# First attention of a two-layer tower: rotary halves rotated two heads at once and moved by transfers, with a new order on the sync queue and on VectorE

## The chip, the cores and the metric

The kernel runs as one program on the 8 cores of one Trainium2 chip, two cores to a batch row of 512 tokens; both compute the first layer for the whole row, and each its half of the second. The metric is the device time of the slowest core in microseconds. Times in the profile are from one profiled execution, read on core 4, which ended last.

## What is computed

The reference is a tower: a bucket bias, attention, a quantised feed-forward, a second attention and a second feed-forward. Only the first attention is touched. Cut to it:

```python
q = rmsnorm(x @ wq_a.T, q_norm_w) @ wq_b.T            # 16 heads of 128 + 64
q_nope, q_pe = q[..., :128], q[..., 128:]
kv = x @ wkv_a.T
kv_c, k_pe = kv[..., :128], kv[..., 128:]
rot = concat([-x2, x1])                               # of the halves x1, x2 of the 64
q_pe, k_pe = q_pe * cos + rot(q_pe) * sin, k_pe * cos + rot(k_pe) * sin
k_nope, v = split(rmsnorm(kv_c, kv_norm_w) @ wkv_b.T)
scores = (q_nope @ k_nope.T + q_pe @ k_pe.T) * 192 ** -0.5, causal
out = softmax(scores) @ v @ wo.T
```

## The kernel before

A core holds 512 tokens, in 4 tiles of 128, and loops over the 16 heads. Every engine has its own hand-written list of steps and meets the others at semaphores. Float32 products are made of parts: a high part (`QNH`, `PTH`, `OTH`, `VOH`) written by ScalarE and a low part (`QNL`, `PTL`, `OTL`, `VOL`), the rest, written by VectorE or GpSimd.

One head `h` on TensorE: score tile 2 (`scores(h, u, 2)`), the product with the values of the head before (`values`), the widest score tile (`scores(h, u, 3)`, a product of `QNH` 512 wide), `turn` 1 (transposes of the probabilities `PR`), the next head's query (`query_latent`), half the output projection, `turn` 2, a rope half (`query_rope`), the other half of the projection, `turn` 3, and score tiles 0 and 1 of the next head. In the text T is the end of the widest score tile. VectorE follows with the row maxima (`tile_max`, `NMX`), reciprocals, and the low parts; ScalarE with exp, the high parts and, from head 4 on, `sum_act`: absolute sums of second-layer weights (`WVO`), three to a head, the first of them ahead of the high part of turned tile 3. GpSimd normalises the probabilities, splits the weights of head h + 2 (`WH`, `WL`) and, from head 7 on, multiplies three pieces of feed-forward weights a head by the scale rows `SW`; VectorE rounds them one head later (`weight_round`). In heads 0 to 5 VectorE takes maxima of five such pieces a head (`weight_peak`), in head 6 the scales (`weight_scales`). `weight_dve(eng, h, j)` is the j-th of these steps.

Rope: two heads (a pair) and half the tokens make one half `j`, computed in head j - 3. Its 128 rows are rotated by VectorE in groups of 32, `QPF` gets the result, and the high and low parts go to `QPS`, each head's in 64 rows.

SP issues all loads in order. `ring_load` fills a ring of three buffers `FW` and waits for `fw_used`, counted when a piece has been used; `sum_load` fills `WVO`. What SP does under its number h happens while the engines are in head h - 1. The lines are from `head_pieces`, `ring_load` and `head_sums`, with `PEAKS` 5, `SCALE_AT` 6, `RING` 3, `SUM_AT` 4 and `SUMS_A_HEAD` 3; `head_muls` gives three pieces a head from head 7 on:

```python
            if 1 <= h <= SCALE_AT:
                return range(PEAKS * (h - 1), PEAKS * h)
            return head_muls(h - 1)
...
                eng.wait_ge(fw_used, i - RING + 1)
...
            return range(max(0, SUMS_A_HEAD * (h - SUM_AT)), max(0, min(SUMS, SUMS_A_HEAD * (h + 1 - SUM_AT))))
```

## Time and profile before

| | us |
|---|---|
| three runs | 531.91, 534.2, 535.67 (median 534.2) |
| the profiled execution | 531.6 |
| its span on core 4, the slowest | 529.8 |
| spans of the eight cores | 516.2 to 529.8 |
| busy on core 4: TensorE, VectorE, ScalarE, GpSimd | 468.8, 369.3, 256.6, 194.9 |
| heads of the first attention, between their widest score tiles | 104.14 to 328.55 |

Between the span and the execution's own time lie 1.8 us, start and end. The busy times are averages over stages with different limits, so they say where to look and no more. In a timeline an engine's row gives the start, the length and, in brackets, how long it had stood idle and what released it. For SP the issue of a transfer is shown, not its flight; how long a transfer took to land is in the lists of transfers.

### The profile page before, as it was taken

The numbers are of one execution on the slowest core, as the hardware profiler recorded it, in microseconds if no ns is written. First come the engines' busy times: TensorE is split into PE (matmuls) and PEld (weight loads), VectorE is DVE, ScalarE is ACT, GpSimd is POOL, SyncE is SP. The second block draws the span as 40 slices with busy tenths as digits, with TensorE's granted clock in tenths as the row PEclk, the third lists the DMA queues.
The fourth block names the chain that finished last, engine by engine and source line by source line (L and its number), as shares of the span: only waits on it lengthen the run. The fifth ranks groups of instructions, "written<-read, shape, count | busy, mean of one in ns | idle before, by whom it ended". The sixth has DMA issues, their size and how long they took to land.

```text
span 529.8 us, 7908 instructions; the slowest of 8 cores (516.2 to 529.8 us)
## 1 busy us (share of the span) xinstructions
PE 468.8 (88%) x2740; PEld 341.9 (65%) x2740; DVE 369.3 (70%) x787; ACT 256.6 (48%) x582; POOL 194.9 (37%) x252
## 2 busy tenths in 40 slices
PE   3799988679999889799999999789898969999896
PEld 1345455557777677678778888545444448999473
DVE  5995422878888887888788856677576767885353
ACT  3254355244445555554655555323323578885153
POOL 0011124043442435567565664673333402330111
PEclk9989999879999999998888888878789999998999
DMA  7962584244545658366434443483000004551001
GB/s 216 274 183 57 150 244 127 76 110 114 128 110 140 164 149 217 98 172 144 117 109 148 115 136 100 169 241 116 0 0 1 1 1 159 160 163 38 0 1 40
DMA packets 36406, 62.10 MB, mean 117 GB/s; under 512 B 3984, under 2 KB 17296, under 8 KB 36112
## 3 DMA queue, kind: packets, MB, share of 16 engines
q1 hardware_dynamic: 36224, 61.35, 40.5%
q10 hardware_dynamic: 144, 0.26, 0.3%
q8 instruction: 22, 0.36, 0.3%
q14 instruction: 16, 0.13, 0.1%
HBM read 57.90 MB, written 3.70 MB: 116 GB/s over the span
## 4 chain that ended last, share of the span: by engine, by line
PE 49%; DVE 24%; ACT 11%; DMA 6%; issue 3%; POOL 3%; SPq 2%; PEldq 1%; POOLq 0%; ACTq 0%; PEld 0%; DVEq 0%
PE PS L1229 6%; PE PS L1231 5%; PE PS L1230 5%; DVE QPF L1065 4%; DVE QPS L1074 4%; PE PS L2089 4%; PE PS L624 3%; PE PS L650 3%; DVE NMX L1081 3%; DMA wqk_scr<-WQKE 3%; PE PS L1556 3%; ACT PR L1183 2%; PE PS L1755 2%; PE PS L1781 2%; PE PS L1756 2%
## 5 line engine op out<-in xcount | busy, mean ns | idle before, releaser
L1031 POOL TENSOR_SCALAR PR<-PR,RSUM 128x128 f32<-128x128 f32 (+1 forms) x64 | 35.0, 555 | 92.7 <-DVE RSUM L1087 92.5
L1183 ACT ACTIVATE PR<-PS,NMX 128x128 f32<-128x128 f32 (+1 forms) x64 | 33.5, 526 | 55.8 <-DVE NMX L1081 55.6
L856 POOL TENSOR_TENSOR FW<-FW,SW 128x704 f32<-128x704 f32 (+1 forms) x27 | 44.6, 1678 | 5.4 <-DMA SW<-scale_scr 4.8
L1229 PE MATMUL PS<-OPS,QNH 128*128 128x128 f32 (+1 forms) x64 | 26.6, 415 | 13.6 <-ACT PR L1183 9.4
L1172 ACT ACTIVATE PTH<-PS 128x256 fp32r<-128x256 f32 (+2 forms) x48 | 23.5, 490 | 27.5 <-PE PS L1288 27.5
L948 POOL TENSOR_SCALAR GW<-GW,WSC 128x1024 f32<-128x1024 f32 x16 | 18.6, 1164 | 46.6 <-DMA GW<-in_c_fc 28.3
L1095 DVE TENSOR_TENSOR PTL<-PS,PTH 128x256 fp32r<-128x256 f32 (+2 forms) x48 | 26.5, 552 | 8.6 <-ACT PTH L1172 8.1
L2089 PE MATMUL PS<-VB,PT 128*128 128x33 f32 x256 | 30.1, 273 | 0.8 <-DVE RS L1936 0.8
L2089 PEld LDWEIGHTS PS<-VB,PT 128*128 128x128 f32 x256 | 29.8, 192 | 1.3 <-issue 1.2
L1081 DVE TENSOR_REDUCE NMX<-PS 128x1 f32<-128x128 f32 (+1 forms) x64 | 29.3, 478 | 0.6 <-PE PS L1276 0.5
L1229 PE MATMUL PS<-VOH,OTH 128*128 128x512 f32 x64 | 27.1, 424 | 1.6 <-DVE OTL L1103 1.6
L1065 DVE TENSOR_TENSOR QPF<-PS,TRIG 32x256 f32<-32x256 f32 x64 | 26.9, 420 | 2.0
L795 ACT ACTIVATE WVO<-WVO 128x512 f32<-128x512 f32 x32 | 20.0, 626 | 16.4 <-DMA WVO<-in_c_projT 8.3
L609 PE MATMUL PS<-WKV,WQN 128*128 128x128 f32 x96 | 15.3, 299 | 13.9 <-DMA WOT<-in_woT 9.1
L1231 PE MATMUL PS<-VOH,OTL 128*128 128x512 f32 x64 | 26.5, 414 | 0.0
L1288 PE MATMUL PS<-CST,PR 128*128 128x128 f32 x144 | 25.5, 289 | 1.1 <-DVE PTL L1095 0.9
L1230 PE MATMUL PS<-VOL,OTH 128*128 128x512 f32 x64 | 26.4, 412 | 0.0
L1229 PE MATMUL PS<-PTH,OPS 128*128 128x256 f32 (+1 forms) x66 | 22.5, 341 | 3.6 <-DVE PTL L1095 3.6
L1087 DVE RECIPROCAL RSUM<-SUM 128x1 f32<-128x1 f32 x64 | 8.8, 156 | 23.4 <-ACT PR L1183 23.2
L624 PE MATMUL PS<-MSK,TAB 128*32 128x512 bf16 x384 | 23.8, 386 | 0.9 <-DVE MSK L497 0.9
L609 PEld LDWEIGHTS PS<-WKV,WQN 128*128 128x128 f32 x96 | 12.9, 205 | 17.4 <-DMA WOT<-in_woT 9.1
L1229 PE MATMUL PS<-OPS,WH 128*128 128x512 f32 x48 | 22.0, 457 | 2.1 <-DVE OTL L1103 2.1
(252 smaller groups left out, 1416.3 us busy)
## 6 DMA issues: line engine op xcount, KB each, us to landing
FW<-in_w_gate_up SPq DMA_DIRECT2D x22, 256.0 KB, 3.1
FW<-in_w1T SPq DMA_DIRECT2D x16, 352.0 KB, 3.4
WOT<-in_woT SPq DMA_DIRECT2D x16, 256.0 KB, 5.0
WVO<-in_c_fc SPq DMA_DIRECT2D x16, 256.0 KB, 5.3
WVO<-in_c_projT SPq DMA_DIRECT2D x16, 256.0 KB, 4.7
GW<-in_c_fc SPq DMA_DIRECT2D x8, 512.0 KB, 3.9
GW<-in_c_projT SPq DMA_DIRECT2D x8, 512.0 KB, 3.7
SW<-scale_scr SPq DMA_DIRECT2D x2, 1664.0 KB, 9.2
```

What stands on the lines that cost most here:

```text
L609: mm = eng.matmul(PS[:, QK_BANK, k * P:(k + 1) * P], WQN[:, u, k * P:(k + 1) * P], WKV[:, u, 0, :], start=True, stop=True)
L624: mm = eng.matmul(PS[32 * r:32 * r + 32, n % 2, :], TAB[:, part, q, :], MSK[:, q, r * S:(r + 1) * S], start=(q == 0 and part == 0), stop=( ...
L856: eng.tensor_tensor(w, w, piece_rows(i)[0], ALU.mult).then_inc(fw_mul, 1)
L1031: eng.tensor_scalar(PR[:, i, 0:(i + 1) * P], PR[:, i, 0:(i + 1) * P], RSUM[:, u, i:i + 1], 1.0, ALU.mult, ALU.mult).then_inc(pn_ready, 1)
L1065: eng.tensor_tensor(QPF[other:other + ROPE // 2, :], rope_psum(j)[r:r + ROPE // 2, :], TRIG[r:r + ROPE // 2, 1, q], ALU.mult).then_inc(qp_ ...
L1081: eng.tensor_reduce(NMX[:, u, i:i + 1], PS[:, bank, col:col + (i + 1) * P], AX, ALU.max, negate=True)\
L1095: eng.tensor_tensor(PTL[:, 0:i + 1, i * P:(i + 1) * P], PS[:, PTB, col:col + (i + 1) * P].rearrange("p (k q) -> p k q", q=P), PTH[:, 0:i + ...
L1183: eng.activation(PR[:, i, 0:(i + 1) * P], PS[:, bank, col:col + (i + 1) * P], ACT.Exp, bias=NMX[:, u, i:i + 1], accum_out=SUM[:, u, i:i + ...
L1229: eng.matmul(out, lhs[0], rhs[0], start=start, stop=False, skip_group_check=skip)
L1230: eng.matmul(out, lhs[0], rhs[1], start=False, stop=False, skip_group_check=skip)
L1231: return eng.matmul(out, lhs[1], rhs[0], start=False, stop=stop, skip_group_check=skip)
L2089: mm = eng.matmul(PS[:, 6 + m % 2, r * (HD + 1):(r + 1) * (HD + 1)], PT1[:, m % 3, r, c * P:(c + 1) * P], VB[:, c, hp, :], start=(c == 0), ...
```

## The change

Rope halves are stored so that the two heads' first quarters and second quarters lie together: the columns of `wpe` and the signs of `TRIG` are rearranged on the host, and VectorE makes two rotations of 64 rows where it made four of 32. ScalarE then writes one high part `QPH` of 128 rows (it wrote two of 64 into `QPS`), VectorE one low part in place in `QPF` (it wrote two of 64 into `QPS`). SP carries both to `QPS` with eight transfers of 32 rows by 256 (`rope_move`). Scores wait for these (`rope_ready`). `PR` is packed, without effect on the instructions.

In VectorE's list of a head the low part of the rope stands one head later, behind `tile_max` 3; the weight steps 0, 1, 2 stand later too. On SP the next head's weights come one round earlier, the move stands behind the first four of five pieces, or the first of three, and the sum loads stand last, behind `weight_sync`, which has the transfers of the scales.

```diff
-    c[:, C_ROPEQ + S:C_ALL] = np.concatenate([sin, -sin] * 2, 1).T
+    c[:, C_ROPEQ + S:C_ALL] = np.concatenate([sin, sin, -sin, -sin], 1).T
     k = np.concatenate([cos, cos, -sin, sin], 1).reshape(TT, P, 2 * ROPE)
...
 
         def weight_sync(eng, h):
 
-            for i in head_pieces(h):
-                ring_load(eng, i)
-            for i in head_sums(h - 1):
-                sum_load(eng, i)
             scr = [scale_scr[r:r + 1, c0:c1].rearrange("o (p t) -> (o p) t", p=P)
                    for r in range(2) for c0, c1 in ((0, ROWS1), (ROWS1, ROWS1 + ROWS2))]
             if h == SCALE_AT + 1:
...
+            QPF = sb("QPF", [P, 2, HALF], F32R, ar)
+            QPH = sb("QPH", [P, 2, HALF], F32R, ar)
 
...
-        HALF_AHEAD, ROTATIONS = 3, 5
+        HALF_AHEAD, ROTATIONS, MOVES = 3, 3, 8
...
-        def rope_stack(j, e):
+        def probs(i):
+
+            return PR[:, i * (i + 1) // 2 * P:(i + 1) * (i + 2) // 2 * P]
+
+        def rope_move(eng, j):
 
             p, i = divmod(j, 2)
-            return QPS[:, 2 * (p % 2) + e, i * HALF:(i + 1) * HALF]
-
-        def rows_of(e):
-
-            return slice(e * ROPE, (e + 1) * ROPE)
+            eng.wait_ge(qp_low, j + 1)
+            if p >= 2:
+                eng.wait_ge(s_ps, 3 * (2 * p - 2))
+            for y, part in enumerate((QPH, QPF)):
+                for e in range(2):
+                    for x in range(2):
+                        to, r = y * ROPE + x * ROPE // 2, x * ROPE + e * ROPE // 2
+                        eng.dma_start(QPS[to:to + ROPE // 2, 2 * (p % 2) + e, i * HALF:(i + 1) * HALF].bitcast(F32),
+                                      part[r:r + ROPE // 2, j % 2, :].bitcast(F32)).then_inc(qp_moved[i], 16)
+
+        def rope_ready(eng, j):
+
+            eng.wait_ge(qp_moved[j % 2], 16 * MOVES * (j // 2 + 1))
 
         def out_part(part):
...
         def a_sync(eng):
-            for h in range(NH):
-                if h == 2:
-                    for u in range(2):
-                        eng.wait_ge(wqk_out[u], 16 * (NH // 2))
-                if h >= 2:
-
-                    eng.wait_ge(wl_ready, h - 1)
-                    head_weights(eng, h % 2, h)
+            for i in range(RING):
+                ring_load(eng, i)
+            eng.wait_ge(rl_ready, 1)
+            rope_weights(eng, 2)
+            for j in range(HALF_AHEAD - 1):
+                rope_move(eng, j)
+            for u in range(2):
+                eng.wait_ge(wqk_out[u], 16 * (NH // 2))
+            for h in range(1, NH):
+                if h + 1 < NH:
+
+                    eng.wait_ge(wl_ready, h)
+                    head_weights(eng, (h + 1) % 2, h + 1)
                 if h % 2 == 0 and h // 2 + 2 < PAIRS:
                     eng.wait_ge(rl_ready, h // 2 + 1)
                     rope_weights(eng, h // 2 + 2)
+                pieces = [i for i in head_pieces(h) if i >= RING]
+                ahead = 4 if len(pieces) == PEAKS else 1
+                for i in pieces[:ahead]:
+                    ring_load(eng, i)
+                if h + 1 < HALVES:
+                    rope_move(eng, h + 1)
+                for i in pieces[ahead:]:
+                    ring_load(eng, i)
                 weight_sync(eng, h)
+                for i in head_sums(h - 1):
+                    sum_load(eng, i)
+            for i in head_pieces(NH):
+                ring_load(eng, i)
+            for i in head_sums(NH - 1):
+                sum_load(eng, i)
             weight_sync(eng, NH)
...
             def rope(j):
 
                 q = slice((j % 2) * HALF, (j % 2 + 1) * HALF)
+                full = QPF[:, j % 2, :].bitcast(F32)
                 eng.wait_ge(qp_ps, j + 1)
                 if j:
-
-                    eng.wait_ge(qp_ready, 2 * j)
+                    eng.wait_ge(qp_sum, j)
+                if j >= 2:
+                    rope_ready(eng, j - 2)
                 eng.tensor_tensor(QPC[:, :], rope_psum(j), TRIG[:, 0, q], ALU.mult).then_inc(qp_prod, 1)
-                for r in range(0, P, ROPE // 2):
-                    other = r ^ (ROPE // 2)
-                    eng.tensor_tensor(QPF[other:other + ROPE // 2, :], rope_psum(j)[r:r + ROPE // 2, :],
-                                      TRIG[r:r + ROPE // 2, 1, q], ALU.mult).then_inc(qp_prod, 1)
+                for r in (0, ROPE):
+                    eng.tensor_tensor(full[ROPE - r:2 * ROPE - r, :], rope_psum(j)[r:r + ROPE, :],
+                                      TRIG[r:r + ROPE, 1, q], ALU.mult).then_inc(qp_prod, 1)
                 eng.wait_ge(qp_prod, ROTATIONS * (j + 1))
-                eng.tensor_tensor(QPF[:, :], QPF[:, :], QPC[:, :], ALU.add).then_inc(qp_sum, 1)
+                eng.tensor_tensor(full, full, QPC[:, :], ALU.add).then_inc(qp_sum, 1)
 
             def rope_low(j):
 
-                eng.wait_ge(qp_hi, 2 * j + 2)
-                for e in range(2):
-                    eng.tensor_tensor(rope_stack(j, e)[rows_of(1 - e), :], QPF[rows_of(e), :],
-                                      rope_stack(j, e)[rows_of(e), :].bitcast(F32), ALU.subtract).then_inc(qp_ready, 1)
+                eng.wait_ge(qp_hi, j + 1)
+                eng.tensor_tensor(QPF[:, j % 2, :], QPF[:, j % 2, :].bitcast(F32), QPH[:, j % 2, :].bitcast(F32),
+                                  ALU.subtract).then_inc(qp_low, 1)
...
                     rope(2)
-                weight_dve(eng, h, 0)
                 tile_max(h, u, 2)
-                tile_recip(h, u, 0)
-                tile_recip(h, u, 1)
-                tile_recip(h, u, 2)
+                for i in range(TT - 1):
+                    tile_recip(h, u, i)
                 if h:
                     head_out(h - 1, 1 - u)
+                tile_max(h, u, 3)
+                for j in range(halves_by(h - 1), halves_by(h)) if h else (2,):
+                    rope_low(j)
+                weight_dve(eng, h, 0)
+                tile_recip(h, u, 3)
+                turned_low(h, u, 1)
                 weight_dve(eng, h, 1)
-                tile_max(h, u, 3)
-                tile_recip(h, u, 3)
-                weight_dve(eng, h, 2)
-                if h == 0:
-                    rope_low(2)
-                turned_low(h, u, 1)
                 if more:
                     query_low(h + 1, 1 - u)
                 if h >= VO_POOL:
                     weights_low(eng, h)
+                weight_dve(eng, h, 2)
                 weight_dve(eng, h, 3)
                 turned_low(h, u, 2)
                 for j in range(halves_by(h), halves_by(h + 1)):
@@ -1139,8 +1165,6 @@
                 if not more:
                     head_out(h, u, 0)
                 turned_low(h, u, 3)
-                for j in range(halves_by(h), halves_by(h + 1)):
-                    rope_low(j)
                 if more:
                     tile_max(h + 1, 1 - u, 0)
                     tile_max(h + 1, 1 - u, 1)
...
             def rope_high(j):
 
                 eng.wait_ge(qp_sum, j + 1)
-                for e in range(2):
-                    eng.activation(rope_stack(j, e)[rows_of(e), :], QPF[rows_of(e), :], ACT.Copy).then_inc(qp_hi, 1)
+                if j >= 2:
+                    rope_ready(eng, j - 2)
+                eng.activation(QPH[:, j % 2, :], QPF[:, j % 2, :].bitcast(F32), ACT.Copy).then_inc(qp_hi, 1)
...
                 p, e = divmod(h, 2)
-                eng.wait_ge(qp_ready, 2 * (2 * p + (1 if i == 1 else 2)))
+                rope_ready(eng, 2 * p + (0 if i == 1 else 1))
```

SP's list around head 7, before: the three pieces, the sum loads, then the scale rows `SW`, which head 7's multiplies on GpSimd wait for.

```order
L278 DMA WQ<-wqk_scr 128x384 [waits wl_ready]
L282 DMA WR<-in_wpe 128x3x128 [waits rl_ready]
L760 DMA FW<-in_w1T 128x704 [waits fw_used] x3
L789 DMA WVO<-in_c_fc 128x512 [waits gs_used,vo_ready_pool] x3
L819 DMA SW<-scale_scr 128x3328 [waits fw_scr]
L278 DMA WQ<-wqk_scr 128x384 [waits wl_ready]
```

The same place in the changed kernel:

```order
L278 DMA WQ<-wqk_scr 128x384 [waits wl_ready]
L282 DMA WR<-in_wpe 128x3x128 [waits rl_ready]
L760 DMA FW<-in_w1T 128x704 [waits fw_used]
L1000 DMA QPS<-QPH 32x256 [waits s_ps,qp_low]
L1000 DMA QPS<-QPH 32x256 x3
L1000 DMA QPS<-QPF 32x256 x4
L760 DMA FW<-in_w1T 128x704 [waits fw_used] x2
L815 DMA SW<-scale_scr 128x3328 [waits fw_scr]
L789 DMA WVO<-in_c_fc 128x512 [waits gs_used,vo_ready_pool] x3
```

The eight moves of half 9, which wait for VectorE's low part in head 7, stand behind the first piece; `SW` has come to stand behind them and ahead of the sum loads.

SP's list for head 4, before: maxima's pieces, then the first three sum loads.

```order
L278 DMA WQ<-wqk_scr 128x384 [waits wl_ready]
L760 DMA FW<-in_w_gate_up 128x512 [waits fw_used] x2
L760 DMA FW<-in_w_down 128x704 [waits fw_used] x3
L789 DMA WVO<-in_c_fc 128x512 [waits vo_ready_pool] x3
L278 DMA WQ<-wqk_scr 128x384 [waits wl_ready]
```

In the changed kernel:

```order
L278 DMA WQ<-wqk_scr 128x384 [waits wl_ready]
L760 DMA FW<-in_w_gate_up 128x512 [waits fw_used] x2
L760 DMA FW<-in_w_down 128x704 [waits fw_used] x2
L1000 DMA QPS<-QPH 32x256 [waits s_ps,qp_low]
L1000 DMA QPS<-QPH 32x256 x3
L1000 DMA QPS<-QPF 32x256 x4
L760 DMA FW<-in_w_down 128x704 [waits fw_used]
L789 DMA WVO<-in_c_fc 128x512 [waits vo_ready_pool] x3
```

The eight moves have come between the fourth piece and the fifth, so all that follows, the sum loads too, is behind them.

VectorE's list in a head with roundings, from `OTL` to the low part of turned tile 2, before (`W1Q` are the roundings, L1074 the two low parts of the rope, ahead of it):

```order
L861 TENSOR_SCALAR W1Q<-FW 128x704
L1081 TENSOR_REDUCE NMX<-PS 128x1
L1087 RECIPROCAL RSUM<-SUM 128x1 x3
L1103 TENSOR_TENSOR OTL<-PS,OTH 128x512
L861 TENSOR_SCALAR W1Q<-FW 128x704
L1081 TENSOR_REDUCE NMX<-PS 128x1
L1087 RECIPROCAL RSUM<-SUM 128x1
L861 TENSOR_SCALAR W1Q<-FW 128x704
L1093 TENSOR_TENSOR PTL<-PS,PTH 128x128
L1095 TENSOR_TENSOR PTL<-PS,PTH 128x2x128
L1053 TENSOR_TENSOR QNL<-PS,QNH 128x512
L1010 TENSOR_TENSOR VOL<-WVO,VOH 128x512
```

In the changed kernel:

```order
L1130 TENSOR_TENSOR OTL<-PS,OTH 128x512
L1108 TENSOR_REDUCE NMX<-PS 128x1
L1101 TENSOR_TENSOR QPF<-QPF,QPH 128x256
L857 TENSOR_SCALAR W1Q<-FW 128x704
L1114 RECIPROCAL RSUM<-SUM 128x1
L1120 TENSOR_TENSOR PTL<-PS,PTH 128x128
L1122 TENSOR_TENSOR PTL<-PS,PTH 128x2x128
L857 TENSOR_SCALAR W1Q<-FW 128x704
L1080 TENSOR_TENSOR QNL<-PS,QNH 128x512
L1019 TENSOR_TENSOR VOL<-WVO,VOH 128x512
L857 TENSOR_SCALAR W1Q<-FW 128x704
L1122 TENSOR_TENSOR PTL<-PS,PTH 128x3x128
```

The first rounding has moved from ahead of the maxima to behind the widest tile's maximum and the rope's low part (L1101), the second behind the low part of turned tile 1, the third behind `QNL` and `VOL`.

## Rows read from the trace of the kernel before

**Rows 1.** Stretches of heads on core 4: busy time by engine, clock, DMA.

```profile
core 4: us, PE busy (x) PEld busy (x) DVE busy (x) ACT busy (x) POOL busy (x), PEclk, DMA share, GB/s
122.34:164.32 41.98, 39.84 (x229) 32.93 (x229) 34.95 (x83) 19.00 (x51) 16.20 (x23) 1.00 0.46 116
164.32:209.29 44.97, 40.13 (x228) 32.70 (x229) 36.05 (x82) 25.12 (x70) 18.61 (x26) 1.00 0.64 173
209.29:225.42 16.13, 13.07 (x77) 10.95 (x77) 12.94 (x22) 8.03 (x23) 8.85 (x9) 1.00 0.44 119
225.42:301.95 76.53, 73.18 (x381) 62.03 (x381) 62.48 (x134) 41.43 (x116) 49.35 (x49) 0.84 0.50 136
301.95:328.55 26.60, 26.53 (x135) 22.49 (x135) 15.20 (x38) 14.86 (x42) 15.74 (x19) 0.81 0.42 127
```

**Rows 2.** TensorE in order of time: start, length, and wait before.

```profile
102.28 0.69 PE L1229 MATMUL PS<-OPS,QNH 128*128 128x384 f32 x1 [2.76 <-DVE QPS L1074]
...
179.47 0.47 PE L1229 MATMUL PS<-OPS,QNH 128*128 128x512 f32 x1 [1.27 <-ACT PR L1183]
...
240.37 0.52 PE L1229 MATMUL PS<-OPS,QNH 128*128 128x512 f32 x1 [0.49 <-ACT PR L1183]
```

**Rows 3.** VectorE in order of time, heads 4 and 9.

```profile
166.78 0.68 DVE L1081 TENSOR_REDUCE NMX<-PS 128x1 f32<-128x512 f32 x1
...
168.38 0.87 DVE L828 TENSOR_REDUCE FAM<-FW 128x1 f32<-128x704 f32 x1
...
176.05 1.74 DVE L1074 TENSOR_TENSOR QPS<-QPF,QPS 64x256 fp32r<-64x256 f32 x2
...
244.68 0.51 DVE L861 TENSOR_SCALAR W1Q<-FW 128x704 bf16<-128x704 f32 x1
...
246.54 1.43 DVE L1010 TENSOR_TENSOR VOL<-WVO,VOH 128x512 fp32r<-128x512 f32 x1
```

**Rows 4.** SP's queue in order of time: issues of transfers.

```profile
167.26 1.38 SPq L789 DMA_DIRECT2D WVO<-in_c_fc  x3
...
194.96 0.43 SPq L816 DMA_DIRECT2D scale_scr<-FSC  x1
...
206.90 0.42 SPq L819 DMA_DIRECT2D SW<-scale_scr  x1
...
230.87 1.33 SPq L789 DMA_DIRECT2D WVO<-in_c_fc  x3
...
291.85 1.33 SPq L789 DMA_DIRECT2D WVO<-in_c_projT  x3
```

**Rows 5.** ScalarE in order of time: first sum of heads 4, 8, 12.

```profile
171.41 0.63 ACT L795 ACTIVATE WVO<-WVO 128x512 f32<-128x512 f32 x1 [0.44 <-DMA WVO<-in_c_fc]
...
235.31 0.63 ACT L795 ACTIVATE WVO<-WVO 128x512 f32<-128x512 f32 x1 [2.72 <-DMA WVO<-in_c_fc]
...
296.45 0.63 ACT L795 ACTIVATE WVO<-WVO 128x512 f32<-128x512 f32 x1 [2.31 <-DMA WVO<-in_c_projT]
```

**Rows 6.** Page, group of the rotations: total busy, mean ns, idle before.

```profile
L1065 DVE TENSOR_TENSOR QPF<-PS,TRIG 32x256 f32<-32x256 f32 x64 | 26.9, 420 | 2.0
```

**Rows 7.** Line 1074 alone: its count and shortest, median, longest ns.

```profile
L1074 DVE TENSOR_TENSOR QPS<-QPF,QPS x32: 418/421/1802, 96.3 to 299.1; 64x256 fp32r<-64x256 f32 x32
```

**Rows 8.** Head 4's widest score tile as a stretch, columns as above.

```profile
164.32:165.79 1.47, 1.47 (x8) 1.07 (x9) 0.54 (x5) 1.16 (x3) 1.27 (x3) 1.00 0.37 75
```

**Rows 9.** GpSimd in order of time from head 7 to 8.

```profile
218.09 5.36 POOL L856 TENSOR_TENSOR FW<-FW,SW 128x704 f32<-128x704 f32 x3 [4.77 <-DMA SW<-scale_scr]
...
226.20 0.83 POOL L1031 TENSOR_SCALAR PR<-PR,RSUM 128x128 f32<-128x128 f32 x2 [1.02 <-DVE RSUM L1087]
```

**Rows 10.** Transfers issued in two stretches: KB each, median us to landing.

```profile
WVO<-in_c_fc SPq DMA_DIRECT2D x3, 256.0 KB, 7.3
...
WVO<-in_c_projT SPq DMA_DIRECT2D x2, 256.0 KB, 3.5
```

**Rows 11.** Page, part 6: both transfers of `SW`.

```profile
SW<-scale_scr SPq DMA_DIRECT2D x2, 1664.0 KB, 9.2
```

19 lines of the change are left out of this document (9 added, 10 removed).

## Prediction, made before the changed kernel was run

> **What bounds the kernel now.** I first looked at where the span lies and which core sets it, then at the first attention head by head, since the diff touches nothing else. Core 4 ends last. A head here runs from the start of one widest score tile (the 512-wide product of `QNH`) to the next. In [rows 1] stand heads 1 to 3, 4 to 6, 7, 8 to 12, and 13 with 14. The reader is to subtract the PE column from the length: TensorE stood still 2.1 us in heads 1 to 3, 4.8 in 4 to 6, 3.1 in head 7, 3.4 in 8 to 12, 0.1 in 13 and 14. That is 13.5 us, all that this stage can give back while TensorE's work is what it is. On core 4 the granted clock was 0.84 and 0.81 in the last two stretches; there TensorE is nearly full and VectorE's relief buys little.
>
> Where TensorE does stand, VectorE is behind it: in head 4 it waited 1.27 us at the fourth score tile for ScalarE's exp [rows 2], and exp waited for the maxima, which stood on VectorE behind the two subtractions that write `QPS`, 1.74 us from 176.05 [rows 3]. So the idea of relieving VectorE there is sound. The question is what it costs on the sync queue (SP), whose transfers other engines wait for. SP's issues are in [rows 4], ScalarE's sums of `WVO` in [rows 5]; the first sum of a head stands ahead of `PTH` of the fourth tile, which leads to `PTL`, `values` and the next score tile. In every head from 8 to 12 ScalarE stood waiting for that load, 2.7 us in head 8 and 2.3 us in head 12 [rows 5]. This load has no slack, and the change issues it later.
>
> **Part by part, VectorE and ScalarE.** Removed per half: two of four rotations and one of two subtractions on VectorE, each about 0.42 us [rows 6, 7], so 1.26 us and, over 16 halves, 20 us; one of two copies on ScalarE, which is not on the path. The subtraction leaves the place ahead of the maxima, and the weight step there goes too. The maxima thus come right after `PTL`, and the 1.27 us stall goes. Taken alone this is worth most of 13.5 us; I put it at 10.
>
> **SP, the moves.** Each half now takes 8 transfers on SP, 128 in all. No row shows a transfer from SBUF to SBUF. Its issue is bounded by the nearest: three loads of 256 KB take 1.38 us, and one of 2 KB took 0.43 [rows 4]. Size makes no difference, so I take 0.47 us with the gap, 3.76 us for a half. The lower bound is that they cost nothing (a rival, below).
>
> The Trainium skill (DMA: Bandwidth & Descriptors, section "Issuing engines are not separate DMA queues") says that the sequencer's time to start a transfer is usually small beside the transfer itself. For 32 KB moves the rows above speak against it. By it the sum would be the second rival's.
>
> **The sum loads, heads 4 to 6.** Let T be the end of the widest score tile, 1.47 us after its start [rows 8]. From T, VectorE does the maximum 0.68, the subtraction 0.42 and a weight maximum 0.87 [rows 3, 7], together 1.97. Only then may SP issue the fourth piece (0.38), then 8 moves and the fifth piece (nine at 0.47, 4.23): the first sum load goes out at T + 6.6. Before, in head 4, it went out at 167.26, T + 1.5 [rows 4]. It landed 4.15 us later, when ScalarE took it at 171.41 [rows 5]. From landing to the next widest tile head 8 took 240.37 less 235.31, 5.06, of which 0.49 was a wait for exp that the new order removes [rows 2, 5]: 4.57. A head then lasts 1.47 + 6.6 + 4.15 + 4.57 = 16.8. Head 6 has four scale transfers in place of the fifth piece, 0.2 more. Three heads: 50.5 against 44.97 [rows 1], so +5.5.
>
> **Head 7, the scale rows.** `SW` (1664 KB) was issued at 206.90, 3.9 us before this head's T, and GpSimd, released by it, began its multiplies at 218.09, 11.2 us later [rows 4, 9], just in time. Now SP must first pass head 7's moves, which wait for the subtraction at T + 1.1: moves 3.76, two pieces 0.94, `SW` goes out at T + 5.8 and has landed at T + 17.0. Behind it GpSimd has three multiplies, 5.36, the split of the next weights, 1.73 (from 223.45 to 225.18, where its wait of 1.02 begins), and two normalisations, 0.83 [rows 9]: T + 24.9. Before, that point was 227.03, T + 16.3. Price +8.6. ScalarE's sum load stands behind `SW` too, and gives T + 23 or so, hidden by this.
>
> **Heads 8 to 12.** Here the first weight rounding replaces the maximum: 0.68 + 0.42 + 0.51 = 1.61 [rows 3, 7]. SP then has the first piece (0.38), 8 moves and two pieces (4.70): T + 6.7. The third rounding has gone behind `QNL` and `VOL`; `VOL` ended at 247.97 in head 9 [rows 3], whose T was about 242.0; with 0.51 and 0.38 that is T + 6.9. So two gates open at the same time. From issue to landing the five heads had 4.44 and 4.60 in the first and last [rows 4, 5], 4.75 in the mean. A head lasts 1.47 + 6.7 + 4.75 + 4.57 = 17.5, five 87.4, against 76.53: +10.9.
>
> **Heads 13 and 14.** Head 13 still has moves, head 14 only the late third rounding. With the shorter landing of 3.5 [rows 10] both last 16.2, less a little since rope is gone: +5.
>
> **Start, head 0 and heads 1 to 3.** The first scores wait for the moves of halves 0 and 1. Before, TensorE's wait for half 1 ended at 102.28 [rows 2]. The subtraction of half 1 now ends some 3.4 us sooner (twice 1.26 us on VectorE, twice 0.43 on ScalarE), but 3.8 us of issue and a landing follow; the shortest landing of a 256 KB load is 3.5 [rows 10], for 32 KB I take 2.3: +2.7. In head 0 the second group of scores then finds the probabilities ready and VectorE's queue shorter, which gives 2.4 back: +0.3, with -1 and +4 as ends. In heads 1 to 3 the fifth piece goes out at T + 6.1 and, with 3.5, lands at T + 9.6, about when VectorE wants it; of the 2.1 us I credit 0.6.
>
> **Sum.** 0.3 - 0.6 + 5.5 + 8.6 + 10.9 + 5 = 29.7 us. The profiled execution took 531.6 us, 2.6 below the median of 534.2: 561 on its scale, 563 beside the median. The other cores have the same queue; none escapes. That TensorE now pauses more may give core 4 back some clock, at most 3 us.
>
> **The bounds.** With every sum load landing after 3.5 us [rows 10] and `SW` after 7.2 (the median of its two transfers is 9.2 [rows 11], this one took 11.2) the sum falls by 3 x 0.65 + 5 x 1.25 + 4.0, about 12, to 551. With a crowded queue three sum loads had a median of 7.3 [rows 10]; half-way to that, at 6.0, ten heads cost 17 more: 580. The subtraction can take up to 1.8 us beside GpSimd [rows 7], but at T GpSimd has nothing but small normalisations.
>
> **Rivals.**
> *First: faster.* VectorE's relief goes through and the loads stay hidden. For it: the 1.27 us stall, and 20 us of VectorE work gone. Price: 10 of the 13.5 us, so 524. It decides at the landing: a head in 8 to 12 has 14.6 us of TensorE work (73.18 / 5 [rows 1]), so the load must land within 1.9 us of issue; the shortest row is 3.5.
> *Second: the moves are cheap to issue.* A 32-partition transfer may occupy SP far less than 0.43 us. Then heads 4 to 6 gain their 4.8 us and heads 1 to 3 their 2.1, head 7 costs 8.6 - 3.8 = 4.8, but heads 8 to 14 stay at +16, since the third rounding opens at the same time: about +13, 547. The skill's sentence above would give this.
> *Third: not what it says.* The rows arrive after the scores want them, so that TensorE waits at `QPS` in every odd head: the moves of an odd half are out at T + 6.1 and with 2.3 to 3.5 us land by T + 8.4 to T + 9.6, and the next head's second score group begins 9 to 10 us after T. Price 0 to 1 us in two of the early heads, 564; later ones wait for the sums anyway. It is inside the forecast's case.
>
> **How the numbers follow.** Forecast case 0.71, between 551 and 580. Cheap moves 0.14, 541 to 553. Faster 0.08, 519 to 530. No change to speak of, by a mix of the last two, 0.05; worse than 580, 0.02. I give 563, and 546 to 580 as the range. A measurement of this kernel tells about 1 per cent from nothing: faster 0.08, same 0.05, slower 0.87.
>
> **What would show it.** In the changed kernel: VectorE busy about 20 us less and no gain from it; SP rows of eight issues at 0.43 each ahead of `WVO`; ScalarE's wait before the first sum of heads 8 to 12 growing from 2 or 3 us to 5; `values` of heads 4 to 14 waiting for `PTL`; a gap of some 8 us on TensorE at head 7 to 8, with GpSimd released late by `SW`; heads of 16.5 to 17.5 us. If the issues are far shorter than 0.4 us, or the sum loads land within 2 us, the forecast is wrong; if heads 7 and 8 together are not some 8 us longer, the step on `SW` is.

## The result, and the profile of the changed kernel

The changed kernel took 612.8 us (median of 4 runs, 611.6 to 615.0) against 533.1 for the kernel before: a ratio of 1.151, 95% interval 1.142 to 1.159. It is 80 us slower; 563 was forecast, with 546 to 580 as the range. Core 5 now ends last, so the rows of the changed kernel are read there. The profiled span went from 529.8 to 609.7 us. Executions in which the cores of one die or both ran longer at a lower clock are left out of every ratio below; of the kernels of experiments 4 and 7 that leaves one execution each (561.0 and 564.2 us), so they have no interval.

First the heads as stretches, as in [rows 1]: the start of head 0's widest score tile to that of head 1, then heads 1 to 3, 4 to 6, 7, 8 to 12, 13 with 14, with busy times by engine and, third from the end, the granted clock.

```profile
core 5: us, PE busy (x) PEld busy (x) DVE busy (x) ACT busy (x) POOL busy (x), PEclk, DMA share, GB/s
110.39:129.57 19.18, 13.19 (x66) 10.61 (x66) 11.00 (x27) 6.20 (x18) 7.35 (x12) 0.86 0.36 104
129.57:180.59 51.02, 42.80 (x229) 36.05 (x230) 32.02 (x72) 17.63 (x48) 16.18 (x24) 0.90 0.37 111
180.59:244.09 63.50, 45.83 (x230) 38.39 (x230) 30.91 (x71) 22.63 (x66) 18.28 (x26) 0.82 0.40 112
244.09:268.29 24.20, 14.51 (x78) 12.47 (x78) 8.21 (x20) 7.55 (x22) 6.74 (x6) 0.78 0.43 152
268.29:368.57 100.28, 74.29 (x382) 63.27 (x382) 47.90 (x115) 37.99 (x110) 46.84 (x53) 0.84 0.38 117
368.57:404.80 36.23, 27.40 (x135) 22.18 (x136) 15.65 (x36) 14.01 (x40) 12.91 (x15) 0.88 0.28 88
```

Most of the loss is standing still. Over these five stretches TensorE's busy time grew by 12 us (192.8 in [rows 1], 204.8 here), its idle time by 57 (13.5 to 70.4). Subtract again the PE column from the length: 8.2 us idle in heads 1 to 3 (2.1 before), 17.7 in heads 4 to 6 (4.8), 9.7 in head 7 (3.1), 26.0 in heads 8 to 12 (3.4), 8.8 in heads 13 and 14 (0.1). Against core 4 before, each stretch beside the term that was forecast:

| | before | after | difference | forecast |
|---|---|---|---|---|
| start to head 1's widest tile | 122.34 | 129.57 | +7.2 | +0.3 |
| heads 1 to 3 | 41.98 | 51.02 | +9.0 | -0.6 |
| heads 4 to 6 | 44.97 | 63.50 | +18.5 | +5.5 |
| head 7 | 16.13 | 24.20 | +8.1 | +8.6 |
| heads 8 to 12 | 76.53 | 100.28 | +23.8 | +10.9 |
| heads 13 and 14 | 26.60 | 36.23 | +9.6 | +5 |
| all behind head 15's widest tile | 201.3 | 204.9 | +3.7 | 0 |

Head 9 shows the mechanism. Its widest tile starts at 288.88, so T is 290.35. SP's issues in order of time (start, length), which answer to [rows 4]:

```profile
291.87 0.34 SPq L760 DMA_DIRECT2D FW<-in_w1T  x1
292.30 2.37 SPq L1000 DMA_DIRECT2D QPS<-QPH  x4
294.71 2.44 SPq L1000 DMA_DIRECT2D QPS<-QPF  x4
297.20 1.05 SPq L760 DMA_DIRECT2D FW<-in_w1T  x2
298.35 0.37 SPq L789 DMA_DIRECT2D WVO<-in_c_fc  x1
```

Eight moves hold SP from 292.30 to 297.20: 4.90 us, 0.61 each. The first sum load goes out at T + 8.0. What waits for it, on VectorE, ScalarE and TensorE (start, length, in brackets the idle time before and its releaser):

```profile
294.67 0.52 DVE L857 TENSOR_SCALAR W1Q<-FW 128x704 bf16<-128x704 f32 x1
...
302.66 0.63 ACT L795 ACTIVATE WVO<-WVO 128x512 f32<-128x512 f32 x1 [7.62 <-DMA WVO<-in_c_fc]
...
303.90 0.69 DVE L1122 TENSOR_TENSOR PTL<-PS,PTH 128x512 fp32r<-128x512 f32 x1 [6.16 <-ACT PTH L1197]
...
304.64 0.79 PE L1254 MATMUL PS<-PTH,OPS 128*128 128x512 f32 x1 [4.93 <-DVE PTL L1122]
```

ScalarE takes up the load 4.3 us after its issue; it has stood 7.62 us for it (2.72 in [rows 5]); the chain to `PTL` releases TensorE after 4.93 us of standing still, and the next widest tile starts at 308.22. In the stretch behind that pause, the product with the values, the granted clock was 0.50, TensorE's lower level of 1.2 GHz:

```profile
305.00:308.22 3.22, 3.22 (x12) 2.93 (x12) 1.07 (x5) 1.77 (x8) 1.97 (x4) 0.50 0.02 5
```

Head 14 shows what that costs: behind a pause of 1.96 us the same product, from its first matmul to the next widest tile, took 1.97 us at a clock of 1.00; behind each pause of heads 4 to 13, 4.3 to 9.7 us long, it took 3.54 to 3.59. So such a pause is paid twice: it lasts, and the work behind it runs slower. The fall needn't stand at the pause's end: in the kernel of experiment 3, behind a pause of 3.16 us (head 9, core 3), the first matmul took 0.50 us, not 0.79, and the clock over the whole product was 0.61.

From the page: the largest idle sums of ScalarE and of the first attention's products on TensorE, TensorE's wait for the moves, and both kinds of move from issue to landing.

```profile
L1254 PE MATMUL PS<-PTH,OPS 128*128 128x256 f32 (+1 forms) x66 | 29.7, 450 | 71.3 <-DVE PTL L1122 71.3
...
L795 ACT ACTIVATE WVO<-WVO 128x512 f32<-128x512 f32 x32 | 19.9, 624 | 92.0 <-DMA WVO<-in_c_fc 56.2
...
L1254 PE MATMUL PS<-OPS,QNH 128*128 128x128 f32 (+1 forms) x64 | 28.7, 449 | 8.9 <-DMA QPS<-QPF 8.7
...
QPS<-QPH SPq DMA_DIRECT2D x64, 32.0 KB, 2.3
QPS<-QPF SPq DMA_DIRECT2D x64, 32.0 KB, 1.9
```

VectorE's relief is there as well: 336.8 us busy against 369.3 before, 32.5 less where 20 was forecast; the low parts of the rope (L1074) had taken 646 ns in the mean, not the median of 421 in [rows 7]. It buys nothing in this order.

### The profile page after: what moved, and what is told of

It reads as the page before. It is cut to its first block, busy times and chain, and to the rows that moved or that the text cites. A ratio compares the mean times of both kernels' runs of the same rounds, so it can differ in the third digit from the quotient of the medians.

```text
span 609.7 us, 7997 instructions; the slowest of 8 cores (591.8 to 609.7 us)
## 1 busy us (share of the span) xinstructions
PE 483.2 (79%) x2740; PEld 357.1 (59%) x2740; DVE 336.8 (55%) x739; ACT 247.0 (41%) x566; POOL 188.8 (31%) x252
## 4 chain that ended last, share of the span: by engine, by line
PE 35%; DVE 17%; DMA 15%; SPq 15%; ACT 7%; issue 5%; POOL 3%; PEldq 2%; POOLq 0%; ACTq 0%; PEld 0%; DVEq 0%
SPq L1000 12%; DMA WVO<-in_c_fc 6%; PE PS L1254 5%; PE PS L1255 4%; PE PS L1256 4%; DMA WVO<-in_c_projT 3%; PE PS L2114 3%; PE PS L650 3%; DMA FW<-in_w_gate_up 2%; SPq L760 2%; PE PS L624 2%; PE PS L1581 2%; DVE PTL L1122 2%; DVE NMX L1108 2%; DVE MSK L497 2%
## 5 line engine op out<-in xcount | busy, mean ns | idle before, releaser
L1254 PE MATMUL PS<-PTH,OPS 128*128 128x256 f32 (+1 forms) x66 | 29.7, 450 | 71.3 <-DVE PTL L1122 71.3
L1254 PEld LDWEIGHTS PS<-PTH,OPS 128*128 128x128 f32 x66 | 18.5, 280 | 74.6 <-DVE PTL L1122 73.3
L852 POOL TENSOR_TENSOR FW<-FW,SW 128x704 f32<-128x704 f32 (+1 forms) x27 | 41.0, 1533 | 58.5 <-DMA FW<-in_w1T 29.0
L1254 PE MATMUL PS<-OPS,QNH 128*128 128x128 f32 (+1 forms) x64 | 28.7, 449 | 8.9 <-DMA QPS<-QPF 8.7
L2114 PE MATMUL PS<-VB,PT 128*128 128x33 f32 x256 | 34.0, 292 | 2.0 <-DVE RS L1961 1.1
L2114 PEld LDWEIGHTS PS<-VB,PT 128*128 128x128 f32 x256 | 33.7, 213 | 2.8 <-issue 2.6
L824 DVE TENSOR_REDUCE FAM<-FW 128x1 f32<-128x512 f32 (+1 forms) x30 | 22.0, 734 | 21.4 <-DMA FW<-in_w_gate_up 13.5
L1255 PE MATMUL PS<-PTL,OPS 128*128 128x256 f32 (+1 forms) x66 | 29.2, 442 | 0.0
L1256 PE MATMUL PS<-PTH,OPS 128*128 128x256 f32 (+1 forms) x66 | 29.1, 441 | 0.0
L624 PE MATMUL PS<-MSK,TAB 128*32 128x512 bf16 x384 | 25.4, 405 | 2.1 <-DVE MSK L497 2.1
L1130 DVE TENSOR_TENSOR OTL<-PS,OTH 128x512 fp32r<-128x512 f32 (+1 forms) x17 | 11.2, 658 | 26.8 <-ACT OTH L1219 26.8
L1256 PE MATMUL PS<-VOH,OTL 128*128 128x512 f32 x64 | 25.2, 394 | 0.0
```

The costliest lines, as they stand in the source:

```text
L624: mm = eng.matmul(PS[32 * r:32 * r + 32, n % 2, :], TAB[:, part, q, :], MSK[:, q, r * S:(r + 1) * S], start=(q == 0 and part == 0), stop=( ...
L852: eng.tensor_tensor(w, w, piece_rows(i)[0], ALU.mult).then_inc(fw_mul, 1)
L1254: eng.matmul(out, lhs[0], rhs[0], start=start, stop=False, skip_group_check=skip)
L1255: eng.matmul(out, lhs[0], rhs[1], start=False, stop=False, skip_group_check=skip)
L1256: return eng.matmul(out, lhs[1], rhs[0], start=False, stop=stop, skip_group_check=skip)
L2114: mm = eng.matmul(PS[:, 6 + m % 2, r * (HD + 1):(r + 1) * (HD + 1)], PT1[:, m % 3, r, c * P:(c + 1) * P], VB[:, c, hp, :], start=(c == 0), ...
```

## Experiments

Times are medians of all executions; ratios, with their 95% intervals, are against the kernel before, run on the same chip.

**1. The sum loads first.** In SP's section of a head:

```diff
+                for i in head_sums(h - 1):
+                    sum_load(eng, i)
                 pieces = [i for i in head_pieces(h) if i >= RING]
...
                 weight_sync(eng, h)
-                for i in head_sums(h - 1):
-                    sum_load(eng, i)
```

> The changed kernel with one thing moved on the sync queue: the sum loads of a head (WVO) are issued first in their section, ahead of the pieces and of the eight moves. Queue theory (the moves hold SP for 4.9 us a half and the sum loads behind them release ScalarE late): the sum loads go out some 7 us earlier, ScalarE's wait of 5 to 9 us before the first sum of heads 4 to 12 goes, and heads 4 to 12 fall from 19.3-22 us to 16-18, as long as heads 1 to 3, where no sum loads exist; about 612 less 9 x 3 and less 2 x 3 for heads 13 and 14: 575 to 585. Heads 7 and 8 stay long by the scale rows SW, still behind the moves. Rival, the order of VectorE (third rounding late) or crowded transfers hold the heads: less than 10 us come back, 602 or more.

Measured: 568.3 us, 1.067 (1.060 to 1.075). 45 us come back, more than expected, so the place of these loads behind the moves was a large price. It did not come back as expected in every head: heads 4 and 5 (core 2) still took 20.4 and 18.9 us (why, experiment 10 shows), heads 6 and 7 took 12.6 and 13.0, but head 8 took 25.2: GpSimd and TensorE there, in order of time.

```profile
251.03 5.20 POOL L852 TENSOR_TENSOR FW<-FW,SW 128x704 f32<-128x704 f32 x3 [13.83 <-DMA SW<-scale_scr]
...
258.64 0.47 PE L1310 MATMUL PS<-CST,PR 128*128 128x128 f32 x1 [10.98 <-POOL PR L1059]
```

The multiplies that wait for `SW` hold the normalisations behind them, as the prediction had it for head 7; ScalarE's own wait had covered that gate in the changed kernel. Taking one gate away showed the next.

**2. The scale rows ahead of the moves too.** Beside the edit of 1:

```diff
                 for i in pieces[:ahead]:
                     ring_load(eng, i)
+                weight_sync(eng, h)
                 if h + 1 < HALVES:
                     rope_move(eng, h + 1)
...
-                weight_sync(eng, h)
```

> As the kernel with the sum loads first, and the four scale transfers and SW also ahead of the moves of their section. Queue theory: SW goes out 5.8 us sooner behind head 7, and the step from head 7 to 8 (24.2 us now) loses about 5 to 6 us more than in the kernel with the sum loads first alone: 570 to 580, 5 us under that kernel. Rival, SW's own flight of 10 us with its three multiplies is what counts and its place does not: the two kernels within 2 us of each other.

Measured: 569.2 us, 1.070 (1.062 to 1.078), as the first. The number is the rival's, the reason neither's. SP and TensorE on core 0:

```profile
231.35 0.42 SPq L815 DMA_DIRECT2D SW<-scale_scr  x1
233.24 4.35 SPq L1000 DMA_DIRECT2D QPS<-QPH  x4
237.63 2.49 SPq L1000 DMA_DIRECT2D QPS<-QPF  x4
...
248.56 0.69 PE L1254 MATMUL PS<-OPS,QNH 128*128 128x384 f32 x1 [8.01 <-DMA QPS<-QPF]
```

`SW` went out 1.9 us ahead of the moves; these were all issued by 240.12 and released TensorE only at 248.56, after 8.01 us of idle time. How long the last four took to land (KB each, median us):

```profile
QPS<-QPF SPq DMA_DIRECT2D x4, 32.0 KB, 8.9
```

Behind a transfer of 1664 KB, with three sum loads issued just ahead of that, a move of 32 KB landed 8.9 us after its issue instead of 2. What `SW` gained, the scores lost.

**3. Four moves in place of eight.** ScalarE writes the high part of both heads into `QPS`, the low parts alone are moved, and the rows of the key are laid out to match:

```diff
-                eng.activation(QPH[:, j % 2, :], QPF[:, j % 2, :].bitcast(F32), ACT.Copy).then_inc(qp_hi, 1)
+                for e in range(2):
+                    eng.activation(rope_stack(j, e), QPF[:, j % 2, :].bitcast(F32), ACT.Copy).then_inc(qp_hi, 1)
...
-            for y, part in enumerate((QPH, QPF)):
-                for e in range(2):
-                    for x in range(2):
-                        to, r = y * ROPE + x * ROPE // 2, x * ROPE + e * ROPE // 2
+            for e in range(2):
+                for x in range(2):
+                    r = x * ROPE + e * ROPE // 2
+                    to = r ^ (ROPE // 2)
```

> The changed kernel with four moves to a half in place of eight: ScalarE writes the high part straight into QPS of both heads (two copies), only the low parts of 32 rows are moved, and the rows of the key are laid out to match; everything keeps its place in every list. Queue theory: an issue costs 0.61 us, so SP is held 2.4 us less in each half; the 11 heads from 4 to 14 each gain 2.4 us, heads 1 to 3 and the start 1 to 2 each: 612 less 30 to 35, 577 to 583. Rival, the price lies in the wait of SP for VectorE's low part and in the order of the lists, not in the number of moves: 605 or more.

Measured: 559.5 us, 1.052 (1.042 to 1.061). 53 us for four transfers a half, more than 2.4 us of issue in each. Stretches of core 3, heads 1 to 3, 4 to 6, 7, 8 to 12, 13 with 14:

```profile
122.00:161.84 39.84, 38.20 (x230) 32.57 (x230) 31.82 (x71) 18.41 (x51) 15.98 (x23) 1.00 0.48 132
161.84:213.25 51.41, 40.78 (x230) 34.15 (x230) 31.23 (x72) 23.66 (x70) 18.69 (x27) 0.95 0.50 130
213.25:235.07 21.82, 15.12 (x77) 12.94 (x78) 8.20 (x20) 7.85 (x23) 6.75 (x6) 0.81 0.46 163
235.07:321.65 86.58, 71.21 (x381) 60.80 (x382) 48.71 (x115) 39.15 (x115) 47.06 (x53) 0.89 0.42 128
321.65:355.88 34.23, 27.23 (x136) 22.42 (x136) 15.81 (x37) 14.08 (x40) 13.37 (x16) 0.85 0.27 89
```

Heads 1 to 3 are down to 13.3 us each, under the 14.0 before, at a clock of 1.00: the fifth piece arrives in time, hardly a pause is left (1.6 us in three heads, 8.2 in the changed kernel), and none of the slower work behind it. From the changed kernel's 51.0 us that is 11.2 less, where three halves of 2.4 us would give 7: so the return is steeper than the issues alone.

**4. VectorE's new order without moves.** The kernel before with the weight steps 0, 1 and 2 at the change's places:

```diff
-                weight_dve(eng, h, 0)
                 tile_max(h, u, 2)
...
-                weight_dve(eng, h, 1)
                 tile_max(h, u, 3)
+                weight_dve(eng, h, 0)
                 tile_recip(h, u, 3)
-                weight_dve(eng, h, 2)
...
                 turned_low(h, u, 1)
+                weight_dve(eng, h, 1)
...
                     weights_low(eng, h)
+                weight_dve(eng, h, 2)
                 weight_dve(eng, h, 3)
```

> The kernel before with only the weight steps 0, 1 and 2 of VectorE's list put where the change has them; rope, the sync queue and all else as before. My prediction's step said that the third rounding behind QNL and VOL opens the third piece at T + 6.9 where it now opens at T + 3.9, and the sum loads stand behind it: seven heads (8 to 14) x 3 = 21 us, less what the maxima gain: 545 to 555. Rival, VectorE's order is harmless or a gain and all of the loss is the moves: 528 to 537.

Measured: 559.3 us against 534.1. That is 25 us, a little more than expected, and far from the rival's 528 to 537: the order is no gain and costs by itself.

**5. The third step alone**, in the kernel before:

```diff
                 tile_recip(h, u, 3)
-                weight_dve(eng, h, 2)
...
                     weights_low(eng, h)
+                weight_dve(eng, h, 2)
                 weight_dve(eng, h, 3)
```

> The kernel before with only the third weight step behind QNL and VOL, the first two where they were. Theory of my prediction: this step alone is the gate of the third piece and of the sum loads behind it: most of the 25 us of the whole new order, 548 to 560. Rival, the first and second step, now behind the maxima, make the difference by the pieces of the early heads or by GpSimd: under 540.

Measured: 558.9 us, 1.057 (1.051 to 1.063): all of it is the third step. Core 3, head 9 (T is 246.22), VectorE, SP, ScalarE:

```profile
250.83 1.10 DVE L1010 TENSOR_TENSOR VOL<-WVO,VOH 128x512 fp32r<-128x512 f32 x1
251.86 2.02 DVE L861 TENSOR_SCALAR W1Q<-FW 128x704 bf16<-128x704 f32 x1
...
246.77 7.46 SPq L760 DMA_DIRECT2D FW<-in_w1T  x2
254.35 0.36 SPq L789 DMA_DIRECT2D WVO<-in_c_fc  x1
...
258.80 0.63 ACT L795 ACTIVATE WVO<-WVO 128x512 f32<-128x512 f32 x1 [6.99 <-DMA WVO<-in_c_fc]
```

The rounding ended at T + 7.7, the sum load behind its piece went out at T + 8.1 (in head 8 before T + 4.0 [rows 4]). Here it took 2.02 us instead of the 0.52 of the changed kernel's head 9, while GpSimd was at two multiplies of pieces (249.66 to 253.49); on one row the connection is not shown.

**6. The changed kernel with VectorE's weight steps as before:**

```diff
+                weight_dve(eng, h, 0)
                 tile_max(h, u, 2)
...
+                weight_dve(eng, h, 1)
                 tile_max(h, u, 3)
...
-                weight_dve(eng, h, 0)
                 tile_recip(h, u, 3)
+                weight_dve(eng, h, 2)
                 turned_low(h, u, 1)
-                weight_dve(eng, h, 1)
...
                     weights_low(eng, h)
-                weight_dve(eng, h, 2)
```

> The changed kernel, all eight moves in place, with only the weight steps 0, 1 and 2 of VectorE's list back where they were before. In the kernel before that order alone cost 25 us. Theory of two gates (the moves and the late third rounding both hold the same third piece and the sum loads behind it, so that taking one away leaves the other): the moves still end some 6 us after T, the sum loads still go out at T + 7 or so: 598 to 610. Rival, the costs add: 612 - 25, 583 to 592.

Measured: 603.4 us, 1.138 (1.131 to 1.146). 9 us, as the gates that cover one another would have it: the order costs 25 us without the moves and 9 with them. Heads 8 to 12, which have moves, took 100.3 us (core 0) as in the changed kernel (core 5); head 14, which has none, took 12.0 in place of 15.7.

**7. Four moves and the old order:** the diffs of 3 and 6 together.

> Four moves in the change's place with the weight steps in the order of before. With eight moves that order gave back 9 us, with none it is worth 25. Theory of gates that cover one another: with four moves ending at T + 4.4 the third rounding, now early, no longer holds the third piece, but the moves still do: a value between, 10 to 20 us under the 559.5 of four moves, 540 to 550. Rival, a sum of costs: 559.5 - 25, 535 or less; or as with eight moves, less than 10: 551 or more.

Measured: 561.5 us, no gain on 559.5. The expectation fell for the time of the kernel, which is that of its slowest core. The middle of the eight spans did gain: 546.5 us in the profiled execution, against 556.0 in that of experiment 3 and 551.0 and 551.9 in two more of its executions. So the old order is worth some 4 to 9 us there, and the slowest core lost it. On that core, 5, the first sum load of head 9 did go out earlier, at T + 5.0, where four moves with the new order had T + 6.3 on core 3, but it landed after 6.7 us against 5.0, and the first of head 7 after 12.9 against 8.9. Why the landings took that long isn't settled.

**8. SP's new order without moves.** The kernel before with the changed `a_sync`, less two steps, and with its `weight_sync` cut as in the change:

```diff
-            for j in range(HALF_AHEAD - 1):
-                rope_move(eng, j)
...
-                if h + 1 < HALVES:
-                    rope_move(eng, h + 1)
```

> The kernel before with the changed kernel's order on the sync queue, but no moves (rope and VectorE's list as before): next weights one round sooner, scale rows ahead of the sum loads, sum loads last. Theory: no piece or sum load then waits for anything it did not wait for already, so the order of SP without moves costs nothing: 529 to 539. Rival, the order of SP by itself costs a part of the 79 us: 545 or more.

Measured: 530.3 us, 0.997 (0.992 to 1.003). Moving these transfers past each other cost nothing, as none of them came to stand behind a wait that it had not stood behind before.

**9. The moves issued by ScalarE.**

```diff
                 weights_high(h, u)
+                if h + 2 < HALVES:
+                    rope_move(eng, h + 2)
                 pieces = head_sums(h)
```

> The changed kernel with the eight moves of halves 3 on issued by ScalarE (behind the high part of the output weights VOH) in place of SP; halves 0 to 2 differ only in that half 2 goes there too. Queue theory: SP is free, the sum loads of heads 4 to 7 go out some 5 us sooner and those of heads 8 to 14 at the third rounding, T + 7, in place of T + 8; but ScalarE is held 4.9 us by its own issues, up to T + 9, which delays the high parts of turned tiles 2 and 3 instead: 585 to 603. Rival, the transfers themselves crowd the queues wherever they are issued: 608 or more. Second rival, ScalarE issues them for next to nothing: under 580.

Measured: 576.5 us, 1.085 (1.076 to 1.093), better than expected. The number is the second rival's, its reason, issues for next to nothing, isn't. Head 7 on core 7, ScalarE's queue and ScalarE:

```profile
237.46 0.51 ACTq L1000 DMA_DIRECT2D QPS<-QPH  x1
...
238.00 2.28 ACTq L1000 DMA_DIRECT2D QPS<-QPH  x3
240.31 2.48 ACTq L1000 DMA_DIRECT2D QPS<-QPF  x4
242.83 0.49 ACT L1195 ACTIVATE PTH<-PS 128x384 fp32r<-128x384 f32 x1 [4.32 <-issue]
```

The issues cost as much there, 5.3 us for eight, and held ScalarE 4.32 us. But SP ran ahead: `SW` went out at 225.92, 9 us before this head's T, and head 7 lasted 16.9 us. The transfers are the same 32 KB; moving who issues them gave back 36 us. The Trainium skill (DMA: Bandwidth & Descriptors, section "Issuing engines are not separate DMA queues") says that using another engine only saves the sequencer's time to start a transfer, usually small beside the transfer. Its first half agrees with this run; the second doesn't here: 0.61 us of issue stands beside a landing of 1.9 to 2.3, and eight of them outlast a landing.

**10. A version for time.** Four moves, the old order of VectorE's weight steps, the sum loads first on SP, the moves behind the first two of three pieces, and `SW` one round sooner, behind the moves of head 6:

```diff
+                for i in head_sums(h - 1):
+                    sum_load(eng, i)
                 pieces = [i for i in head_pieces(h) if i >= RING]
-                ahead = 4 if len(pieces) == PEAKS else 1
+                ahead = 4 if len(pieces) == PEAKS else 2
...
+                if h != SCALE_AT + 2:
+                    weight_sync(eng, h)
                 if h + 1 < HALVES:
                     rope_move(eng, h + 1)
+                if h == SCALE_AT + 1:
+                    weight_sync(eng, h + 1)
...
-                weight_sync(eng, h)
-                for i in head_sums(h - 1):
-                    sum_load(eng, i)
```

> Four moves to a half, VectorE's weight steps in the order of before, the sum loads first on SP, the moves behind the first two of three pieces, the scale rows SW one round sooner (right behind the moves of head 6, ahead of those of head 7). Queue theory: SP is held 2.4 us by moves that nobody stands behind but the third piece, which is then at T + 4 as before; VectorE keeps its 1.26 us less a half; SW lands before head 7's multiplies. The stall before the fourth tile's exp goes: 520 to 530, a little faster than before. Rival, the third piece and the moves' landing still hold GpSimd or the scores: 535 to 550.

Measured: 524.4 us, 0.984 (0.980 to 0.989). Heads 4 and 5 still took 20.0 us (core 6): VectorE's first maximum of a weight piece came late, its piece having been issued behind three sum loads.

```profile
165.96 0.69 DVE L826 TENSOR_REDUCE FAM<-FW 128x1 f32<-128x512 f32 x1 [5.73 <-DMA FW<-in_w_gate_up]
```

**11. The same with three pieces ahead of the sum loads** in the heads that have five:

```diff
+                early = 3 if len(pieces) == PEAKS else 0
+                for i in pieces[:early]:
+                    ring_load(eng, i)
                 for i in head_sums(h - 1):
                     sum_load(eng, i)
-                for i in pieces[:ahead]:
+                for i in pieces[early:ahead]:
```

> As the kernel with four moves, the old order of the weight steps, the sum loads first and SW early (524.4 us), but in the heads with five pieces the sum loads stand behind the first three pieces. There heads 4 and 5 lasted 20.0 us: VectorE waited 5.7 us for the first piece of the head, issued behind three sum loads. Theory: these two heads return to about 14.5, which is worth 8 to 10 us: 512 to 518, clearly faster than before. Rival, the sum loads then land late again in heads 4 and 5 and half of it is lost: 519 to 524.

Measured: 514.2 us, 0.973 (0.967 to 0.979): 18 us faster than the kernel before. Stretches of core 0 for heads 1 to 3, 4 to 6, 7, 8 to 12, 13 with 14:

```profile
118.01:157.63 39.62, 38.72 (x231) 32.57 (x230) 31.04 (x73) 18.99 (x53) 16.71 (x25) 1.00 0.49 135
157.63:196.83 39.20, 38.80 (x230) 32.34 (x230) 29.89 (x71) 23.54 (x70) 18.20 (x26) 1.00 0.67 183
196.83:213.71 16.88, 14.20 (x79) 12.14 (x78) 9.95 (x21) 7.93 (x23) 7.29 (x7) 0.91 0.88 245
213.71:279.98 66.27, 63.75 (x381) 54.38 (x382) 52.85 (x114) 38.89 (x114) 51.06 (x51) 1.00 0.54 161
279.98:303.25 23.27, 23.27 (x135) 19.33 (x135) 15.46 (x39) 14.54 (x42) 15.09 (x19) 1.00 0.36 108
```

TensorE is all but full outside head 7, and the clock is 1.00 there. In head 7 the 16 DMA engines were 88% busy, and TensorE waited 2.68 us for the moves.

**12. The lists of 11 with all eight moves**, that is 11 without the diff of 3; its sync list is this:

```python
                for i in pieces[:early]:
                    ring_load(eng, i)
                for i in head_sums(h - 1):
                    sum_load(eng, i)
                for i in pieces[early:ahead]:
                    ring_load(eng, i)
                if h != SCALE_AT + 2:
                    weight_sync(eng, h)
                if h + 1 < HALVES:
                    rope_move(eng, h + 1)
```

> The same lists as the previous kernel with all eight moves a half (high and low parts). It tells place from number: with the place mended, only the last piece of a head and the moves' own landing stand behind the issues. Theory that the place is most of the loss: 530 to 545, against 603 to 613 for eight moves in the change's place. Rival, the number counts wherever they stand: over 555.

Measured: 548.1 us, 1.038 (1.031 to 1.046). It lies between the 530 to 545 expected and the rival's 555. The places in the lists were worth about 65 us with eight moves (613 to 548), and going from eight to four, with the places mended, 34 more (548 to 514); the two together are more than the 80 us lost, as the kernel of experiment 11 is faster than the kernel before. The largest part of the 34 us, comparing core 3 here with core 0 of experiment 11, lies in heads 1 to 3, 53.4 us against 39.6. There the fifth piece still stands behind the eight moves, and the product with the values waited as in the changed kernel:

```profile
155.61 0.79 PE L1260 MATMUL PS<-PTH,OPS 128*128 128x512 f32 x1 [3.43 <-DVE PTL L1128]
```

In heads 8 to 12, 75.2 us against 66.3, it comes back through the third piece. Its multiply on GpSimd holds the normalisations, core 3:

```profile
287.18 1.70 POOL L852 TENSOR_TENSOR FW<-FW,SW 128x704 f32<-128x704 f32 x1 [3.36 <-DMA FW<-in_w1T]
...
293.55 0.33 PE L1316 MATMUL PS<-CST,PR 128*128 128x128 f32 x1 [4.07 <-POOL PR L1065]
```

## Why the prediction was right and wrong

**From head 4 on the mechanism held in the main; the sum did not, and the steps for the start and heads 1 to 3 failed.** The sum loads behind the moves, ScalarE waiting for them, `values` waiting for `PTL`, VectorE's relief without gain are as forecast: experiment 1 shows the price of the loads' place, experiments 3 and 12 that of the moves. The time lay 33 us above the upper end of the range. On the profiled spans the sum had 29.7 us and 79.9 were measured; of the 50.2 between, 13 lie in heads 4 to 6, 13 in 8 to 12, 10 in 1 to 3, 7 in the start and 5 in 13 and 14. (534.2 and 29.7 make 563.9, not 563, which matters little.) The terms one by one:

**The issue of a move, 0.47 us.** It is 0.61, so 4.9 us for a half, not 3.76. The nearest row was a transfer of 2 KB [rows 4]; that size makes no difference was concluded from transfers of another kind, none of them within SBUF. The same step shifts every head from 1 to 13.

**Heads 4 to 6, +5.5 forecast, +18.5 measured.** By the prediction's own steps a head was T + 6.6, landing 4.15, then 4.57. Measured on core 5: sum loads out at T + 8.9, 8.4 and 8.7, landings of 6.1, 4.5 and 5.8, and 5.56 or 5.57 from landing to the next tile. In the mean of the three heads that exceeds the steps by 2.1 us up to the issue, 1.3 in the landing and 1.0 behind it, 13.1 for the three heads. The upper bound allowed longer landings only.

**From landing to the next widest tile, 4.57.** It was 5.52 to 5.57 in every head from 4 to 13, because behind such a pause the product with the values ran at a granted clock of 0.50 (0.51 in head 8), as in head 9 above. The score tile behind it is often slowed too: in head 11 the maximum starts 0.83 us after the T that the 1.47 of [rows 8] gives. The prediction said that pauses "may give core 4 back some clock"; they took it away: core 4's mean clock fell from 0.920 to 0.895, and only in heads 13 and 14 did it rise there, from 0.81 to 0.89. This sign was wrong.

**Heads 8 to 12, +10.9 forecast, +23.8 measured.** The load went out at T + 8.8 in the mean, not T + 6.7: 1.1 by the longer issues and 0.5 by the slowed score tile ahead of it (the maximum starts 0.0, 0.0, 0.5, 0.8 and 0.9 us after T); the last 0.5 was not followed up. It landed after 4.2, not 4.75, and then came the 5.56: 8.84 + 4.19 + 5.56 + 1.47 = 20.06 a head, 100.3 for five. The step "two gates open at the same time" was wrong in one half: in head 9 the third rounding ended at 295.19, T + 4.8, and the moves at T + 6.8 held alone. The step had put it at T + 6.9 by the end of `VOL` in the kernel before, where `VOL` took 1.43 us [rows 3]; in the changed kernel it took 0.68 and ended at T + 4.4. It does hold as a gate where the moves are gone: experiments 4 and 5 price it at 25 us on the kernel before, experiment 6 at 9 beside the moves.

**Head 7, +8.6 forecast, +8.1 measured.** The size is right, in part by luck: the gate that closed last was the other one that the prediction named and called hidden, and the two lay close together. The sum load behind `SW` was out at T + 7.7, landed 9.4 us later, and 5.57 more give T + 22.7. GpSimd began its multiplies at 262.17, T + 16.6 (17.0 forecast). Experiment 1 laid that gate bare.

**Heads 1 to 3, -0.6 forecast, +9.0 measured.** This step failed outright. The fifth piece stands behind the moves. In head 2 it was issued at 155.27, T + 8.0 instead of T + 6.1; VectorE and TensorE then:

```profile
158.41 0.69 DVE L824 TENSOR_REDUCE FAM<-FW 128x1 f32<-128x512 f32 x1 [2.72 <-DMA FW<-in_w_gate_up]
...
159.87 0.80 PE L1254 MATMUL PS<-PTH,OPS 128*128 128x512 f32 x1 [3.25 <-DVE PTL L1122]
```

"About when VectorE wants it" was a margin of nothing, and 1.9 us of lateness became 3.25 of pause and a slow product behind it. With four moves the stretch takes 39.8 us (experiment 3).

**Start and head 0, +0.3 forecast, +7.2 measured.** The sixteen moves of halves 0 and 1 took 9.9 us of issue in a row, and TensorE waited for both:

```profile
103.59 0.48 PE L1254 MATMUL PS<-OPS,QNH 128*128 128x128 f32 x1 [4.92 <-DMA QPS<-QPF]
...
108.53 0.69 PE L1254 MATMUL PS<-OPS,QNH 128*128 128x384 f32 x1 [2.17 <-DMA QPS<-QPF]
```

**Heads 13 and 14, +5 forecast, +9.6 measured.** Head 13 was a head like 8 to 12 (20.5 us), head 14 without moves took 15.7, where 16.2 was forecast.

**The rivals.** Moves cheap to issue: no, 0.61 us. Rows arrive late: not the forecast's 0 to 1 us; 8.7 us of TensorE's waiting, most of it at the start. Faster: not as changed; but the relief was real, and experiments 10 and 11 collect it, 18 us, more than the 13.5 that the prediction took as all the stage could give back. That bound was core 4's idle time, and core 4 was one of two cores with a low clock in heads 8 to 14 (0.84 and 0.81 [rows 1]). Core 0 of the kernel before had 0.98 and 1.00 there (heads 8 to 12, 13 with 14; columns as in [rows 1]):

```profile
220.32:294.54 74.22, 67.08 (x380) 55.57 (x381) 61.79 (x134) 41.91 (x116) 49.09 (x49) 0.98 0.46 140
294.54:319.49 24.95, 23.62 (x134) 19.43 (x135) 14.57 (x38) 14.52 (x42) 15.23 (x18) 1.00 0.41 127
```

It stood still 16.5 us in the five stretches and was busy 183.8; in experiment 11 core 0 stood still 6.5 and was busy 178.7, 15.0 us less together. So at nearly the same clock about 10 us are pauses gone and 5 are shorter work, which was not followed up. The 3.7 us behind head 15 were not looked into.

## What to carry to other kernels

A transfer costs the queue its issue, and a small one no less: here 0.61 us for 32 KB where 256 KB took 0.46. Count the issues that stand ahead of every transfer with no slack, put those first that wait for nothing, and those that wait for a fresh result last. Where several gates stand behind one queue, price each alone and together, since removing one shows the next. A step forecast to be just in time has no margin: give it a range that ends in a pause, and allow for a slower clock behind the pause. Read what a stage can give back on more than one core: the slowest may be slow for a reason of its own.

## What the runs showed of the hardware

An issue of a 32-partition transfer within SBUF took 0.61 us on SP and 0.67 on ScalarE, where 256 KB loads took 0.46 [rows 4]. Such a transfer landed after 1.9 to 2.3 us, but 8.9 us after its issue behind one of 1664 KB issued 1.9 us ahead. The product behind TensorE's pause of 4.93 us in head 9 ran at a granted clock of 0.50 (1.2 GHz), where the forecast had expected pauses to give clock back; it took 3.58 us, against 1.97 at a clock of 1.00 behind a pause of 1.96 us in head 14. Pauses are not the only thing that goes with a lower clock: core 4 of the kernel before had 0.81 in heads 13 and 14 with 0.1 us of standing still [rows 1], while core 0, in the same execution, had 1.00. So the clock of 1.00 in four of five stretches of experiment 11 (core 0) doesn't show that fewer pauses raised it; core 0 had 0.98 to 1.00 before.
